# Four graph layers in one kernel: the small first layer as single steps in the first period's order tables, one weight stage, and a SiLU over two blocks at once

### Which function is being tuned?

```python
x, adj                                   # (16, 1024, 256), (16, 1024, 1024), float32
# layer 0: only the first 25 nodes of each graph; five groups of these nodes
h = relu(layernorm(x));  fused = 0
for g, idx in enumerate(GROUPS):         # 25, 9, 7, 6 and 6 nodes
    A = norm_adj(adj[:, idx][:, :, idx] + I)
    t = relu(A @ (h[:, idx] @ W1[g]) + b1[g])             # 256 -> 512
    fused[:, idx] += softmax(fusion_w)[g] * relu(A @ (t @ W2[g]) + b2[g])
x = x + fused
# layer 1
x = x + adj @ (relu(layernorm(x)) @ Wa) + bias1
# layer 2
h = relu(layernorm(x))
x = x + relu(concat(h, (adj / rowsum) @ h) @ Wb + bias2)
# layer 3
a = epsilon * h3 + adj @ h3              # h3 = relu(layernorm(x))
u = a @ W1 + b1                          # 256 -> 1024
u = silu(u * rsqrt(mean(u * u) + 1e-6) * rms_weight)
x = x + u @ W2 + b2                      # 1024 -> 256
```

### What does the change do?

Layer 0 is cut into steps of its own (`vstat`, `vdeg`, `vtr`, `vy`, `vw1`, `vw2`, `vout`, `vs2`, `vres` and so on), and the FIRST tables of all engines are rewritten so that these steps stand among those of graph 0; the functions `layer_0` and the table BEGUN go. The order of the other periods stays, but for one more loading step. The four weights share one stage of 8 KB per partition. `x` is no weight stage any more, and graph 0's rows from layer 0 go into it by DMA from the accumulators in SBUF. The scale of the SiLU moves into the step before it (`hid`, with `b1 * rms_weight` as bias), so that one instruction covers 512 elements.

```diff
-        stage_a, stage_b = sb("stage_a", [P, ND, D], scope=early), sb("stage_b", [P, 2 * ND, D], scope=early)
-        stage_1, stage_2 = sb("stage_1", [P, ND, H], scope=early), x
+        stage = sb("stage", [P, 2 * H], scope=early)
...
+                elif kind == "stage":
+                    i = step[1]
+                    if i >= 2:
+                        sp.wait_ge(w_ok, i)
+                    sp.dma_start(main_weights[i][2], t_in[("L1_gnn_weight", "L2_gnn_weight", "L3_gnn_W1", "L3_gnn_W2")[i]].rearrange(
+                        "(d p) e -> p d e", p=P)).then_inc(w_in, 16)
...
                 elif kind == "load_x":
                     half = step[1]
                     if g > 0:
                         sp.wait_ge(tail_ok, upto(g - 1, NT, (half + 1) * TH))
-                    elif half == 0:
-                        sp.wait_ge(w_ok, 4)
-                        sp.wait_ge(v_stored, 16 * V_TILES)
-                    else:
-                        sp.wait_ge(w_ok, 4)
                     if half == 0:
-                        sp.dma_start(x[0:F0, 0, :], scratch[g, 0:F0, :]).then_inc(x_in[0], 16)
...
+                elif kind == "load_first":
+                    if g > 0:
...
+                    else:
+                        sp.wait_ge(v_done, NG)
+                        sp.dma_start(x[0:F1, 0, :], V[1]["acc"][0:F1, 0, :]).then_inc(x_first_in, 16)
+                        sp.dma_start(x[F1:F0, 0, :], V[0]["acc"][F1:F0, 0, :]).then_inc(x_first_in, 16)
...
+                    if g == 0 and L == 1 and t == 0:          # in h_hi, ScalarE
+                        act.wait_ge(v_stored[1], 16 * TILES[1])
+                        act.wait_ge(x_first_in, 32)
+                        act.wait_ge(w_ok, 4)
...
-                        last = nc.scalar.activation(hid[:, k, :], src[:, q, :], ACT.Identity, bias=b1_col[:, k:k + 1])
+                        last = nc.scalar.activation(hid[:, k, :], src[:, q, :], ACT.Identity, bias=b1w_col[:, k:k + 1],
+                                                    scale=rmsw_col[:, k:k + 1])
...
-                    for q in range(2):
-                        k = 2 * p + q
-                        last = nc.scalar.activation(hid[:, k, :], hid[:, k, :], ACT.Silu, scale=rmsw_col[:, k:k + 1])
-                    last.then_inc(silu_ok, 1)
+                    pair = hid[:, 2 * p:2 * p + 2, :]
+                    nc.scalar.activation(pair, pair, ACT.Silu).then_inc(silu_ok, 1)
...
             "dve": """                                     # FIRST, the piece around the change of layers
+                vres.3.0@0 vres.3.1@0 vs2.4.0@0 turn.6@0 adj_lo.5@0 vs2.4.1@0 vres.4.0@0 vres.4.1@0 turn.7@0 adj_lo.6@0
+                turn.8@0 bn.1.0@0 bn.1.2@0 aggr.1.0@0 aggr.1.2@0 w_lo.3@0 norm.1.0@0 adj_lo.7@0 h_lo.1.0@0 turn.9@0 norm.1.1@0
...
             "pe": """                                      # FIRST, its begin
+                vtr.0.0.0@0 vtr.0.0.1@0 vtr.0.0.2@0 vtr.0.0.3@0 vy.0@0 vw1.0.0@0 vw1.0.1@0 vtr.1.0.0@0 vw1.0.2@0 vtr.1.0.1@0
+                vw1.0.3@0 vtr.1.1.0@0 vy.1@0 vw2.0.0@0 vtr.1.1.1@0 vw2.0.1@0 vw2.0.2@0 vw1.1.0@0 vw2.0.3@0 vout.0.0@0
+                vw1.1.1@0 vw1.1.2@0 vtr.1.2.0@0 vout.0.1@0 vout.0.2@0 vw1.1.3@0 vy.2@0 vout.0.3@0 vw2.1.0@0 vw2.1.1@0
...
+                vout.3.0@0 vw1.4.0@0 vw1.4.1@0 vw1.4.2@0 vw1.4.3@0 vout.3.1@0 vw2.4.0@0 vw2.4.1@0 vout.4.0@0 vout.4.1@0
+                agg2.1.0@0 agg1.1.0.0@0 agg2.1.1@0 agg1.1.0.1@0 agg2.1.2@0 agg2.1.3@0 agg2.1.4@0 agg2.1.5@0 agg2.1.6@0
```

More of the change, by code:

```diff
@@ L140, in f @@
             return view.bitcast(f32)
-        main_weights = ((wa_hi, wa_lo, stage_a), (wb_hi, wb_lo, stage_b), (w1_hi, w1_lo, stage_1), (w2_hi, w2_lo, stage_2))
+        main_weights = ((wa_hi, wa_lo, stage[:, 0:2 * D].rearrange("p (d e) -> p d e", e=D)),
+                        (wb_hi, wb_lo, stage[:, 2 * D:6 * D].rearrange("p (d e) -> p d e", e=D)),
+                        (w1_hi, w1_lo, stage[:, :].rearrange("p (d e) -> p d e", e=H)),
+                        (w2_hi, w2_lo, stage[:, :].rearrange("p (d e) -> p d e", e=D)))
         w_in, w_hi_ok, w_ok = sem("w_in"), sem("w_hi_ok"), sem("w_ok")
[L146 to L149, removed]
+        ident_in, vectors_in, v_vectors_in, const_ok = sem("ident_in"), sem("vectors_in"), sem("v_vectors_in"), sem("const_ok")
+        mask_in = [sem("mask_in0"), sem("mask_in1")]
+        v_x_in, v_adj_in = [sem("v_x_in0"), sem("v_x_in1")], [sem("v_adj_in0"), sem("v_adj_in1")]
+        TILES = [v["tiles"] for v in V]
+        OF_GROUP = [(s, n) for s, v in enumerate(V) for n in range(v["ng"])]
         v_w_in = [sem("v_w_in0"), sem("v_w_in1")]
@@ L188, in gnn_stack @@
         eps_ok = sem("eps_ok")
-        X_DMAS = 3
+        X_DMAS = 2
         RING_USES = 12
@@ L196, in upto, with ring_0, turn_0 @@
             return graph * per_graph + n
+        def ring_0(g, t):
+            return sum(2 * TILES[OF_GROUP[n][0]] for n in range(g)) + t + 1
+        def turn_0(s, n, t):
+            return sum(v["ng"] * v["tiles"] for v in V[:s]) + n * TILES[s] + t + 1
         def ring_use(graph, n):
@@ L298, in gnn_stack @@
+                plain.14@1 ld.15@1 plain.15@1 ld.0@2 ld.1@2 plain.0@2 store.0@0 plain.1@2 ld.2@2 plain.2@2 plain.3@2 plain.4@2
+                plain.5@2 ld.3@2 store.1@0 plain.6@2 plain.7@2 plain.8@2 load_first@2 ld.4@2 ld.5@2 plain.9@2 ld.6@2
+                load_x.0@2 ld.7@2 store.2@0 ld.8@2 ld.9@2 ld.10@2 plain.10@2
             """,
             "pool": """
-                xb.0@0 xb.1@0 xb.2@0 xb.3@0 xb.4@0 xb.5@0 xb.6@0 rstd.2.0@0 xb.7@0 rstd.2.1@0 hs.0@0 hs.1@0 hs.2@0 hs.3@0
-                rstd.3.0@0 fsum.0@0 fsum.1@0 tail.0@0 fsum.2@0 tail.1@0 tail.2@0 tail.3@0 fsum.3@0 fsum.4@0 rstd.3.1@0
@@ L302, in gnn_stack @@
[L302 to L306, removed]
@@ L307, in gnn_stack @@
-                sum.0.2@1 tail.4@1 sum.0.3@1 rstd.1.0@2 rms.0@1 tail.5@1 tail.6@1 tail.7@1 xb.0@2 sum.1.0@1 sum.1.1@1
-                rstd.1.1@2 xb.1@2 sum.1.2@1
+                vrs.0@0 vrs.1@0 vpow.0@0 vvectors@0 vb2@0 vpow.1@0 vectors@0 rstd.1.0@0 rstd.1.1@0 prepare@0 xb.0@0 xb.1@0
+                xb.2@0 xb.3@0 rstd.2.0@0 hs.0@0 xb.4@0 xb.5@0 xb.6@0 xb.7@0 rstd.2.1@0 hs.1@0 hs.2@0 hs.3@0 fsum.0@0
+                rstd.3.0@0 fsum.1@0 fsum.2@0 tail.0@0 tail.1@0 fsum.3@0 fsum.4@0 tail.2@0 rstd.3.1@0 tail.3@0 fsum.5@0
@@ new lines, in gnn_stack @@
+                tail.4@0 tail.5@0 fsum.6@0 rstd.1.0@1 fsum.7@0 sum.0.0@0 tail.6@0 sum.0.1@0 tail.7@0 sum.0.2@0 sum.0.3@0
+                rms.0@0 rstd.1.1@1 sum.1.0@0 sum.1.1@0 xb.0@1 sum.1.2@0 sum.1.3@0 xb.1@1 xb.2@1 xb.3@1 xb.4@1 xb.5@1 xb.6@1
+                rms.1@0 rstd.2.0@1 xb.7@1 hs.0@1 sum.2.0@0 hs.1@1 rstd.2.1@1 sum.2.1@0 sum.2.2@0 sum.2.3@0 hs.2@1 rms.2@0
+                hs.3@1 rstd.3.0@1 sum.3.0@0 fsum.0@1 fsum.1@1 sum.3.1@0 tail.0@1 fsum.2@1 tail.1@1 fsum.3@1 sum.3.2@0 fsum.4@1
+                sum.3.3@0 tail.2@1 fsum.5@1 rstd.3.1@1 fsum.6@1 rms.3@0 tail.3@1 fsum.7@1 sum.0.0@1 sum.0.1@1 tail.4@1
@@ L309, in gnn_stack @@
+                rstd.1.0@2 tail.5@1 sum.0.2@1 sum.0.3@1 rms.0@1 tail.6@1 xb.0@2 tail.7@1 xb.1@2 rstd.1.1@2 sum.1.0@1 sum.1.1@1
+                sum.1.2@1
             """,
             "act": """
-                rowsum.0@0 rowsum.1@0 adj_hi.8@0 h_hi.1.0@0 h_hi.1.1@0 rowsum.2@0 adj_hi.9@0 rowsum.3@0 h_hi.1.2@0 h_hi.1.3@0
-                h_hi.1.4@0 h_hi.1.5@0 adj_hi.10@0 rowsum.4@0 adj_hi.11@0 h_hi.1.6@0 rowsum.5@0 adj_hi.12@0 h_hi.1.7@0
-                rowsum.6@0 pt_hi.1.0.0@0 adj_hi.13@0 pt_hi.1.0.1@0 rowsum.7@0 adj_hi.14@0 rowsum.8@0 adj_hi.15@0 rowsum.9@0
@@ L335, in gnn_stack @@
+                act_hi.3.0@0 silu.3.1@0 rowsum.9@2 pt_hi.3.0.0@1
             """,
             "dve": """
[L337 to L340, removed]
@@ L531, in do @@
             def do(step, g):
                 kind = step[0]
-                if kind == "ld":
+                if kind == "vx":
+                    s = step[1]
+                    for t in range(TILES[s]):
+                        sp.dma_start(V[s]["x"][:, t, :], graph_rows(x_d, V[s], t)).then_inc(v_x_in[s], 16)
+                elif kind == "vident":
+                    sp.dma_start(ident[:, :], t_in["identity"]).then_inc(ident_in, 16)
+                elif kind == "vmask":
+                    s = step[1]
+                    sp.dma_start(V[s]["mask"][:, :, :], t_in[f"pair_mask_{s}"]).then_inc(mask_in[s], 16)
+                    sp.dma_start(V[s]["self_"][:, :], t_in[f"self_{s}"]).then_inc(mask_in[s], 16)
+                    sp.dma_start(V[s]["member"][:, :], t_in[f"member_mask_{s}"]).then_inc(mask_in[s], 16)
+                elif kind == "vw":
+                    n = step[1]
+                    if n >= 2:
+                        sp.wait_ge(v_ring_mm, ring_0(n - 2, TILES[OF_GROUP[n - 2][0]] - 1))
+                    sp.dma_start(v_w1[:, n % 2], t_in["L0_gnn_W1"][n].rearrange("(d p) e -> p d e", p=P)).then_inc(v_w_in[n % 2], 16)
```

(209 more changed lines are left out.)

406 lines of the change are left out of this document (115 added, 291 removed).

### What does the profiler show before the change?

How to read it: one execution, slowest core, us unless ns; L and a number is a source line. 1 busy time by engine, 2 the same in 40 slices (tenths; PEclk the granted TensorE clock), 3 DMA queues, 4 the chain that set the end, 5 groups by cost and what they waited for, 6 DMA issues and landing times.

```text
span 2364.7 us, 43192 instructions
## 1 busy us (share of the span) xinstructions
PE 2257.5 (95%) x14084; PEld 2016.7 (85%) x14084; DVE 1710.9 (72%) x3673; ACT 1383.4 (59%) x3378; POOL 1055.1 (45%) x1368
## 2 busy tenths in 40 slices
PE   4758999999999999999999999999999999999999
PEld 3546898898989889898989889898988989898898
DVE  3455778678786868778686877868687786868665
ACT  1233656566565746656565666656566665656557
POOL 2014444454444445444444544454444445445443
PEclk9879999999999999999999999999999999999999
DMA  5352524243242424324242433424242342424100
GB/s 147 79 120 72 103 54 101 61 86 83 70 90 59 98 60 86 81 69 93 54 99 59 95 77 70 92 59 91 62 96 72 73 90 65 89 63 99 28 10 23
DMA packets 621924, 181.77 MB, mean 77 GB/s; under 512 B 548287, under 2 KB 587175, under 8 KB 621703
## 3 DMA queue, kind: packets, MB, share of 16 engines
q1 hardware_dynamic: 620551, 177.90, 33.3%
q0 software_dynamic: 480, 1.07, 0.3%
q10 hardware_dynamic: 672, 0.05, 0.0%
HBM read 161.50 MB, written 17.43 MB: 76 GB/s over the span
## 4 chain that ended last, share of the span: by engine, by line
PE 86%; DVE 5%; issue 4%; DMA 2%; POOL 1%; ACT 1%; SPq 0%; DVEq 0%; ACTq 0%; POOLq 0%
PE ps L1137 27%; PE ps L1139 27%; PE ps L1138 27%; PE ps L1198 1%; DVE y L986 1%; PE ps L1124 1%; DMA x_rows<-in_x 1%; PE ps L1257 1%; PE ps L1115 1%; PE ps L1249 1%; DVE blocks L940 1%; DVE h_lo L992 1%; DMA v_x<-in_x 1%; DVE sq_sum L1054 1%; POOL sq_sum L660 0%
## 5 line engine op out<-in xcount | busy, mean ns | idle before, releaser
L1137 PE MATMUL ps<-adj_hi,h_hi 128*128 128x512 f32 x1536 | 619.3, 403 | 46.7 <-DVE h_lo L992 39.7
L1139 PE MATMUL ps<-adj_hi,h_lo 128*128 128x512 f32 x1536 | 609.2, 397 | 0.0
L1138 PE MATMUL ps<-adj_lo,h_hi 128*128 128x512 f32 x1536 | 608.1, 396 | 0.0
L660 POOL TENSOR_TENSOR sq_sum<-sq_sum,sq 128x256 f32<-128x256 f32 x384 | 324.5, 845 | 250.3 <-ACT sq L799 234.6
L1137 PEld LDWEIGHTS ps<-adj_hi,h_hi 128*128 128x128 f32 x1536 | 291.5, 190 | 100.7 <-issue 28.6
L1139 PEld LDWEIGHTS ps<-adj_hi,h_lo 128*128 128x128 f32 x1536 | 289.5, 188 | 68.5
L1138 PEld LDWEIGHTS ps<-adj_lo,h_hi 128*128 128x128 f32 x1536 | 291.9, 190 | 46.9
L1137 PE MATMUL ps<-w_hi,act_hi 128*128 128x256 f32 x1024 | 292.5, 286 | 1.6 <-DVE tail L1074 1.6
L799 ACT ACTIVATE sq<-ps,b_col 128x256 f32<-128x256 f32 x512 | 213.9, 471 | 133.7 <-POOL sq_sum L660 51.3
L1137 PE MATMUL ps<-ac_hi,w_hi 128*128 128x256 f32 x1024 | 290.9, 284 | 0.6 <-DVE ac_lo L1043 0.3
L1139 PE MATMUL ps<-w_hi,act_lo 128*128 128x256 f32 x1024 | 289.6, 283 | 0.0
(11 more groups left out here) (136 smaller groups left out, 5179.9 us busy)
## 6 DMA issues: line engine op xcount, KB each, us to landing
blocks<-in_adj SPq DMA_DIRECT2D x1024, 64.0 KB, 2.3
plain<-in_adj SPq DMA_DIRECT2D x256, 256.0 KB, 2.7
out_x<-tail SPq DMA_DIRECT2D x64, 256.0 KB, 2.3
x_rows<-in_x SPq DMA_DIRECT2D x16, 512.0 KB, 3.9
x_rows<-in_x SPq DMA_DIRECT2D x16, 384.0 KB
v_w<-in_L_gnn_W SPq DMA_DIRECT2D x10, 512.0 KB, 5.2
x_rows<-in_x SPq DMA_DIRECT2D x16, 103.0 KB
stage<-in_L_gnn_W SPq DMA_DIRECT2D x1, 1024.0 KB, 7.7
```

The source lines that it names most:

```text
L660: nc.gpsimd.tensor_tensor(sq_sum[:, :], sq_sum[:, :], sq[:, q, :], ALU.add).then_inc(sum_ok, 1)
L1137: nc.tensor.matmul(o, w_hi, m_hi, start=start, stop=False, skip_group_check=skip)
L1138: nc.tensor.matmul(o, w_hi, m_lo, start=False, stop=False, skip_group_check=skip)
L1139: return nc.tensor.matmul(o, w_lo, m_hi, start=False, stop=stop, skip_group_check=skip)
```

### How long did it take before?

| what | before |
|---|---|
| measured median | 2368.54 us |
| the profiled execution, its time | 2366.47 us |
| its span | 2364.7 us |
| TensorE busy | 2257.5 us (95%) |
| VectorE, ScalarE, GpSimd busy | 1710.9, 1383.4, 1055.1 us |
| chain that ended last, share of TensorE | 86% |
| granted clock of TensorE, whole run | 0.988 |
| longest wait of TensorE, in the first 260 us, on the split of layer 1's first rows (`h_lo`, L992) | 24.3 us |
| all waits of TensorE from 260 us to the end | 18.4 us in 22 waits; 12.4 us in 13 of them on `h_lo` |

### What was expected?

The prediction took TensorE to bound the kernel in the steady periods, with the gain mainly in the first 145 us. Its terms, 12 + 12 + 3 + 4 = 31 us, gave 2338 us, range 2320 to 2354.

### Faster or slower?

Faster: a run takes 2.5% less time than it did.

The kernel takes 2308.03 us (median of 4 runs, 2305.63 to 2309.46) against 2368.84 us before (4 runs): ratio 0.9745, 95% interval 0.9733 to 0.9758, 60.8 us faster.

The account below looks back on a forecast made before the run.

Parts of the forecast that it names:

- Bounding the kernel: Whole kernel: TensorE bounds the steady periods, idling 9.5 of 1424 us, so the change pays mainly in the first 145 us.
- the steady waits and the tail: Steady periods and end of the kernel: a saving of 4 us.
- the overlap forecast: Layer 0's matmuls: placing the next group's first matmuls among those of the group before regains about 12 of 18 idle us.
- the 92 us: Layer 0: TensorE's time from first matmul at 26.16 us to complete result at 121.84 us, taken as about 92 us.
- The gap between the layers: Change from layer 0 to 1: TensorE's 24.3 us wait shrinks by about 12 us, with x there early.
- The copy of the 25 rows: Change of layers: only 25 rows of x still come from SBUF, taking about 3 us.
- the statistics to the first matmul: Change of layers: statistics, normalisation and split stay, at some 8 to 9 us.
- Behind the gap: Matmuls after the change of layers: a shorter pause, where the granted clock is 0.57, gives back about 3 us.
- The SiLU: ScalarE: fewer, wider instructions save over 60 of 221.9 us there, but ScalarE is off the path.
- The way to the slower side: First graph's warm-up: queue and engine stalls eat the gain, TensorE empty some 10 us longer; 2380 us, chance of slower 0.04.

### Why was the prediction too small?

**The main cause.** Most of the gain is layer 0's matmul stage, from TensorE's first transpose to its last output matmul: 91.9 us before, 59.3 us after, so 32.6 of the 57.4 us between the two profiled spans. Two things held it up before. First, the hand-over between groups on ScalarE's in-order queue: the copy of a group's hidden layer waited for the accumulation of the group before, and stood behind an adjacency copy that waited for a transpose, which VectorE reached only after that accumulation and the split of a main weight. Second, the groups stood in series on TensorE. With the new kernel's other tables kept and only the series put back, the stage grew by 10.6 us; with the wait for the accumulation put back on top, it grew by another 15.2 us. These two runs explain 25.8 of the 32.6 us; the division holds for this order, as the wait was not put back with the groups interleaved. From the other side, moving in the kernel before the adjacency copies behind the hidden layer and the wait to an earlier event took 12.4 us off the stage (ratio 0.9950); moving the wait alone left the kernel's time as it was (1.0005).

The remaining 6.8 us were not isolated; 3.4 of them are idle time. The trace offers a reason that no run tested: in the kernel before, the first weight's matmuls waited 5.9 us, put down to issue, mostly behind copies of main weights' high parts on ScalarE, and 2.6 us in the new kernel with the series and the wait for the accumulation put back.

**Bounding the kernel: right in the main.** The prediction placed the gain in the first 145 us, since TensorE bounds the steady periods. Ahead of layer 1's first matmul 47.4 of the 57.4 us were saved. From graph 0's first broadcast of the RMS factor on, 1.4 us were saved in over 2,100; the prediction had counted 4 us for the steady waits and the tail.

**Layer 0: the overlap forecast was there, the larger part was missing.** This is the step that failed: "I expect about 12 of the 18 us back". It named one mechanism, the next group's matmuls between those of the group before, and it held the matmuls' busy time fixed. Undoing that mechanism alone cost 10.6 us, near the 12, but 3.5 of them were overlap of busy spans. Two terms were put at nothing. One is the hand-over on ScalarE: idle time fell from 20.3 to 2.0 us, nearly all of it, and 7.8 us came back with the wait for the accumulation. The other is the clock inside the stage. Its mean was 0.87, so the durations that were added up had been taken partly at the lower level; in a stage without long pauses it was 1.00, and a matmul of the first weight fell from 527 to 428 ns. Busy time fell by 14.3 us, 10.2 of them in shorter matmuls. Putting that wait back shows the double price: against the same kernel without it, 7.8 us more idle time came with 7.4 us more busy time, at a clock of 0.90 instead of 1.00. The Trainium skill, page "TensorE: Matmul & The Clock Gate", section "What's actually happening", has 1.2 GHz for an idle array and 2.4 GHz for a busy one; the trace of that run agrees, with 16 equal matmuls taking 3.71 us before a pause and 5.67 us behind it. A slip in reading changed little: the 92 us run to the last output matmul at 118.07 us, while to the result at 121.84 us it is 95.7 us.

**The gap between the layers: right in kind, a little high.** A saving of 12 us was forecast, from 24.3 us down; the gap became 14.4 us, so 9.9 us were saved. With the loads of x moved back behind layer 0's stores the gap was 22.0 us, so the early loads carry 7.5 us of it; the other 2.4 us were not isolated. The copy of the 25 rows took 3.3 us from its issue to VectorE's first step on them, as forecast, and the statistics to the first matmul 6.5 us, less than the 8 to 9 us forecast. The gap was not shorter for two reasons that the chain shows: the copy, whose rows were complete at 82.46 us, was issued at 85.18 us from a SyncE queue that was still issuing adjacency loads, and a small GpSimd step took 2.17 us (below).

**Behind the gap: right in sign, the mechanism not borne out.** The prediction counted 3 us of matmul time that a shorter gap would give back through the clock. From layer 1's first matmul to graph 0's first broadcast 8.6 us were saved: TensorE idled 6.2 us less and was busy 2.4 us less. With x loaded late the gap was 22.0 us again, yet this stretch took 105.6 us against 107.2 us in the new kernel, and TensorE was busy 97.4 us against 98.9 us. So the nearness of 2.4 to 3 us is luck. All the kernels with the new tables lie at 105.6 to 107.2 us here, whatever was undone, and those with the old tables at 114.9 to 115.8 us. So the saving belongs to what the kernels with the new tables share, most likely the rewritten order of graph 0's own steps; no run tried which part of it.

**The start: left out.** The first matmul begins 4.9 us earlier; VectorE's first step, the statistics of x, begins at 10.38 instead of 17.79 us. The prediction gave it no term, and no run undid it.

**The SiLU: rightly off the path.** With the two narrow instructions put back the kernel kept its ratio, 0.9747 against 0.9745; ScalarE's busy time rose by 23.7 us without moving the kernel's time. The SiLU did save ScalarE the "over 60 us", 154.5 us against 221.9, but the step ahead took 45.8 us of it back: 252.2 us of busy time instead of 206.4, at 563 instead of 471 ns for one. The prediction left this cost out.

**The way to the slower side** was that the shared queues and in-order engines stall each other. It did occur in part: the fourth weight's split ahead of the first norm, and the wait in SyncE's queue, both stand in the gap, at about 1.9 and 2.7 us, and did not eat the gain.

### What carries over to other kernels?

Where an engine with an in-order queue serves two streams, look at what stands ahead of the step that another engine waits for: in the kernel before, moving the hidden layer's semaphore wait alone left the kernel's time as it was, and moving the neighbouring adjacency copies as well took 12 us off. When estimating a stage in which TensorE pauses, read its granted clock before adding up durations: at 0.87 the matmul times were not a floor, and closing the pauses paid about twice here, 7.4 us of busy time beside 7.8 us of idle time for one wait.

### What was not expected of the hardware?

A GpSimd addition over 128 x 4 elements (`ve`), 0.25 us as a rule in the kernel after, took 2.17 us in the gap. Its neighbours in the timeline of that kernel:

```profile
90.11 2.26 DVE L951 TENSOR_TENSOR w_lo<-stage,w_hi 128x2048 fp32r<-128x2048 f32 x1
90.28 2.17 POOL L639 TENSOR_SCALAR ve<-mv 128x4 f32<-128x4 f32 x1 [59.47 <-DVE mv L992]
```

It begins 0.17 us after VectorE's split of the fourth weight and ends 0.08 us after it; the same 2.17 us stand in the run with the groups in series and in the one with x late. The Trainium skill, page "SBUF — State Buffer", section "SBUF: two separate sides", says that a VectorE operation with two SBUF inputs holds a port pair against a GpSimd operation that reads SBUF, until it ends. The trace agrees, 2.17 against 0.25 us. In the kernel before, where no such split stood beside it, the first of these additions took 0.23 us; no run took the split away from the new kernel, so the cause is read from the traces and not isolated.

A per-partition scale beside the bias made ScalarE's 128 x 256 step ahead of the SiLU dearer, 563 ns against 472 ns with the bias alone put back. The Trainium skill, page "ScalarE: Activation LUTs", section "What ACT_TABLE_LOAD costs", has about 93 ns for each such operand; the 91 ns measured here agree. So one SiLU of 632 ns in place of two of 506 ns saved ScalarE only 23.7 us in all: about two thirds of what the wider SiLU saved went into the step ahead of it.
